# Reordering and pacing the loads of a kernel's first normalization, with a table load and the means moved ahead

### What is the reference?

```python
x = x + _L0_attn_ref(_layernorm(x), Wq, bq, Wk, bk, Wv, bv, Wo, bo)   # 16 heads of 64, rotary, causal
x = x + _L0_ffn_ref(_layernorm(x), w_gate, w_up, w_down)              # 1024 -> 2816 -> 1024

def _layernorm(x, axis=-1, eps=1e-5):
    m = jnp.mean(x, axis=axis, keepdims=True)
    v = jnp.var(x, axis=axis, keepdims=True)
    return (x - m) / jnp.sqrt(v + eps)

def _L0_ffn_ref(x, w_gate, w_up, w_down):     # fp4_linear: inputs AND weights
    gate = fp4_linear(x, w_gate)              # go through blockwise FP4
    y = fp4_linear(x, w_up)                   # quantize + dequantize
    h = jax.nn.silu(gate) * y
    return fp4_linear(h, w_down)
```

### What does the change do?

The loads of x tiles 0 and 1 become the first issues of SyncE, ahead of the identity and the mask; tiles 2 to 7 are issued each only when the tile two before it has landed; the biases for Q and K follow them. The first half of w_v is the first issue of GpSimd's queue; the biases bvs and bos and then the first Q and K weights follow it, the latter only once x tile 3 has landed. The first weight chunk (`w_load(0)`) is issued before the rotary tables; chunks 1 and 2 are issued in the loop's rounds 0 and 2 (all three in round 0 before). The second half of w_v and the second Q and K weights are issued once x tiles 15 and 13 have landed (7 before). A square root on one column stands first in ScalarE's list, behind the constants. `ln1_negm` of a pair of tiles stands ahead of `ln1_stats` of the tile after, and several modelled lags are changed.

```diff
--- before.py
+++ after.py
@@ -547,24 +547,20 @@
 
     with root, nc.Block() as block:
 
-        for t, src in ((idn, idn_h), (mneg, msk_h)):
-            idn_ld = dma("sync", sIDN, t[:], src)
-        bqk_ld = dma("sync", sBQ, bqk[:], bqk_h)
         wq_ld = {}
 
         def load_wqk(p, waits=()):
             wq_ld[p] = dma("gpsimd", sWQ[p % 2],
                            wqk[p % 2].ap().rearrange("p c n -> p (c n)"),
                            wqk_h[p], waits)
-        dma("gpsimd", sCST, bvs[:], bv_h)
-        cst = dma("gpsimd", sCST, bos[:], bo_h)
-
         def consts(v):
             v.memset(nb12[:], -12.0)
             v.memset(ones32[:], 1.0)
             v.memset(zero64[:], 0.0)
             return v.memset(ones1[:], 1.0)
         v_cst = dve(consts, [])
+        act((lambda c: c.activation(ri2[:, 0:1], ones32[:, 0:1], AFT.Sqrt)),
+            [(sDVE, v_cst)], cost=1.6)
 
 
         x_ld = {}
@@ -578,8 +574,10 @@
 
         def load_xa(t):
             w = [(sACT, a_norm[t - NXA])] if t >= NXA else []
+            if 2 <= t < NXA:
+                w = [(sX[t - 2], x_ld[t - 2])]
             x_ld[t] = dma("sync", sX[t % NXA], x_a[t % NXA][:], x_v[:, t, :],
-                          w, lag=6.0 + (2.0 * t if t < NXA else 0.0))
+                          w, lag=6.0 if t < 2 else 4.0)
 
         def ln1_stats(t):
             k = t % 2
@@ -766,8 +764,13 @@
                 q, q, s, Alu.add)), [(sDVE, v2)])
 
         rope_tb = {}
-        for t in range(NXA):
+        load_xa(0)
+        load_xa(1)
+        for t, src in ((idn, idn_h), (mneg, msk_h)):
+            idn_ld = dma("sync", sIDN, t[:], src)
+        for t in range(2, NXA):
             load_xa(t)
+        bqk_ld = dma("sync", sBQ, bqk[:], bqk_h)
         wv_ld = {}
         wv_v = wv_h.rearrange("p (c n) -> p c n", c=KC)
 
@@ -775,14 +778,19 @@
             n = slice(512 * h, 512 * h + 512)
             for c in (slice(0, 4), slice(4, 8)):
                 wv_ld[h] = dma("gpsimd", sWV[h], wv.ap()[:, c, n],
-                               wv_v[:, c, n], waits, lag=16.0)
+                               wv_v[:, c, n], waits, lag=12.0)
         load_wv(0)
-        load_wqk(0)
-        dma("sync", sTAB, cosb[:], cos_h, lag=20.0)
-        tab = dma("sync", sTAB, sinb[:], sin_h, lag=20.0)
+        dma("gpsimd", sCST, bvs[:], bv_h)
+        cst = dma("gpsimd", sCST, bos[:], bo_h)
+        load_wqk(0, [(sX[3], x_ld[3])])
+        w_load(0)
+        dma("sync", sTAB, cosb[:], cos_h, lag=8.0)
+        tab = dma("sync", sTAB, sinb[:], sin_h, lag=8.0)
 
         v2 = 0
         for t in range(-4, NT + 2):
+            if t % 2 == 0 and 0 <= t + 2 < NT:
+                vn = ln1_negm((t + 2) // 2, sq)
             if t + 4 < NT:
                 v2 = ln1_stats(t + 4)
             if 0 <= t < NT:
@@ -795,18 +803,16 @@
                 act_before([(sPE, p_tr[t])])
                 ln1_evac(t)
             if 0 <= t + 2 < NT:
-                if t % 2 == 0:
-                    vn = ln1_negm((t + 2) // 2, sq)
                 ln1_apply(t + 2, vn)
                 if t + 2 + NXA < NT:
                     load_xa(t + 2 + NXA)
             if t + 4 < NT and t % 2 == 1:
                 sq = ln1_rstd((t + 4) // 2, v2)
-            if t == 0:
-                for i in range(3):
-                    w_load(i)
-                load_wv(1, [(sX[7], x_ld[7])])
-                load_wqk(1, [(sX[7], x_ld[7])])
+            if t in (0, 2):
+                w_load(1 + t // 2)
+            if t == 6:
+                load_wqk(1, [(sX[5], x_ld[13])])
+                load_wv(1, [(sX[7], x_ld[15])])
             dve_until(sch.clock["tensor"])
         while act_tasks:
             act_until(1e9)
```

### Where does the old version spend its time?

The page is one execution under the profiler, slowest core; times in us unless marked ns, Lnnn a source line. Parts: engine busy times, 40 slices in busy tenths (PEclk is TensorE's granted clock), DMA queues, the critical chain, the costliest instruction groups (busy, mean ns, idle before and its releaser), DMA issues.

```text
span 1253.8 us, 18241 instructions; the slowest of 8 cores (1236.1 to 1253.8 us)
## 1 busy us (share of the span) xinstructions
PE 1071.3 (85%) x6120; PEld 457.4 (36%) x6120; DVE 1009.1 (80%) x1079; ACT 764.6 (61%) x1000; POOL 137.4 (11%) x229
## 2 busy tenths in 40 slices
PE   1798888988888888887896589999999999999996
PEld 1343333332332333322232234444444444444443
DVE  4597987688796999896865478888888988888875
ACT  3577878787787888887745444444444444444442
POOL 1001120111121110102311000000000000000000
PEclk9899999998998999987898879999999999999999
DMA  9957676857587584868899810000000000000000
GB/s 220 261 99 157 158 150 144 164 140 162 128 172 174 121 167 94 175 171 220 217 207 180 258 47 34 34 35 34 34 18 34 23 29 35 34 34 35 17 18 34
DMA packets 112508, 140.09 MB, mean 112 GB/s; under 512 B 79296, under 2 KB 83616, under 8 KB 111520
## 3 DMA queue, kind: packets, MB, share of 16 engines
q1 hardware_dynamic: 101008, 105.22, 35.1%
q0 software_dynamic: 9680, 27.40, 10.4%
q10 hardware_dynamic: 1728, 6.29, 1.7%
HBM read 96.29 MB, written 27.13 MB: 98 GB/s over the span
## 4 chain that ended last, share of the span: by engine, by line
PE 31%; DVE 25%; ACT 17%; issue 13%; DMA 10%; POOL 2%; SPq 1%; DVEq 0%; ACTq 0%; POOLq 0%
PE ps L692 8%; ACT PT L969 6%; PE ps L943 4%; PE ps L1001 4%; PE ps L1356 4%; DVE h_u L319 4%; DVE h_u L1387 4%; DMA wgT<-qq 3%; DVE sm_bm L302 3%; PE ps L663 3%; DVE h_y L337 3%; DVE h_u L332 3%; ACT h_y L324 2%; DMA dn<-den 2%; PE ps L991 2%
## 5 line engine op out<-in xcount | busy, mean ns | idle before, releaser
L969 ACT ACTIVATE PT<-ps,nb 128x1024 bf16<-128x1024 f32 (+1 forms) x320 | 304.3, 996 | 19.7 <-PE ps L950 8.7
L324 ACT ACTIVATE h_y<-h_u 128x1024 f32<-128x1024 f32 (+1 forms) x48 | 47.3, 986 | 245.7 <-DVE h_u L319 245.7
L1356 PE MATMUL ps<-wgT,xqT 128*128 128x512 bf16 (+1 forms) x768 | 172.3, 368 | 6.3 <-ACT h_u L1378 4.7
L1356 PE MATMUL ps<-wuT,xqT 128*128 128x512 bf16 (+1 forms) x768 | 169.7, 364 | 0.0
L1400 PE MATMUL ps<-wdT,hqT 128*128 128x512 bf16 x704 | 161.1, 381 | 6.3 <-ACT hqT L1329 6.3
L943 PE MATMUL ps<-qk 64*128 64x512 bf16 (+3 forms) x640 | 119.7, 366 | 46.0 <-ACT PT L969 32.7
L692 PE MATMUL ps<-xlT,wqk 128*128 128x512 bf16 x512 | 127.4, 394 | 28.9 <-ACT PT L969 28.1
L1001 PE MATMUL ps<-PT,vat 128*64 128x512 bf16 (+3 forms) x640 | 124.1, 387 | 0.3 <-ACT PT L969 0.2
L332 DVE SCALAR_TENSOR_TENSOR qx<-qy,qx 128x1024 f32<-128x1024 f32 (+1 forms) x68 | 80.8, 1189 | 40.6 <-ACT qy L324 40.5
L1356 PEld LDWEIGHTS ps<-wuT,xqT 128*128 128x128 bf16 x768 | 75.8, 99 | 79.3 <-issue 4.1
L1356 PEld LDWEIGHTS ps<-wgT,xqT 128*128 128x128 bf16 x768 | 74.0, 99 | 78.4 <-issue 11.0
(11 more groups left out here) (95 smaller groups left out, 1523.8 us busy)
## 6 DMA issues: line engine op xcount, KB each, us to landing
qx<-wu SPq DMA_DIRECT2D x22, 512.0 KB, 4.7
qx<-wg SPq DMA_DIRECT2D x22, 512.0 KB, 5.0
x_a<-x SPq DMA_DIRECT2D x16, 512.0 KB, 16.5
qx<-wd SPq DMA_DIRECT2D x16, 512.0 KB, 4.5
x_t<-x POOLq DMA_DIRECT2D x16, 512.0 KB, 14.2
out<-x_t SPq DMA_DIRECT2D x16, 512.0 KB, 2.6
sw<-qk SPq DMA_DIRECT2D x56, 128.0 KB, 2.4
rb<-rscr POOLq DMA_DIRECT2D x28, 256.0 KB, 4.5
```

The source lines that it names most:

```text
L969: exp_a[n] = act((lambda c: c.activation(PT[j].ap()[:, :, o:512], sc[:, :, o:512], AFT.Exp, bias=nb12.ap(), scale=0.125)), ws, cost=0.31 + ...
L1356: ins = te.matmul(bank[:, 0:cn], xqT[t % 2].ap()[:, kc, :], w.ap()[:, n0:n1, kc, :], start=(kc == 0), stop=(kc == KC - 1))
```

### How long did it take before?

| | us |
|---|---|
| time before, median of 3 (lowest, highest) | 1255.59 (1253.14, 1259.25) |
| span of the profiled execution, slowest core (fastest core) | 1253.8 (1236.1) |
| PE busy over the span | 1071.3 (85%) |
| DVE busy | 1009.1 (80%) |
| ACT busy | 764.6 (61%) |
| first exponential of attention starts | 97.90 |
| `x_a<-x`: 16 loads of 512 KB, median from issue to landing | 16.5 |
| `wv_b<-wv`: 4 loads, the same, over the first 110 us | 20.5 |
| DMA time of queue q1 (x, wd, tables) in the first 110 us | 59.8%, 17.12 MB |
| DMA time of queue q0 (w_v, wqk) in the first 110 us | 23.2%, 3.67 MB |

### Faster or slower?

Change in run time: -0.61%.

Over 20 runs each, the kernel with the change took 1249.14 us in the median (1242.5 to 1306.53), the kernel before 1259.24 us (1249.91 to 1321.59). The ratio of their times is 0.9939, 95% interval 0.991 to 0.9969: 0.6% faster. The medians include runs in which the cores of one die had a lower clock; the ratio leaves those out, so it is not the quotient of the medians.

What follows compares the result with a forecast made beforehand. The prediction took the first 98 us as limited by transfers at first, then TensorE. About 12 us gained by the first exponential, less about 3 us in attention, took 9 us off 1255.59: 1246 us, between 1235 and 1256.

Steps and rivals of the forecast that it cites:

- First transposes at 12 us: Start of TensorE's work: first transposes estimated at 12 us instead of 16.75, with x tile 0 and the means earlier.
- First V projection 7.5 us sooner: TensorE's first hole: w_v no longer shares its queue with eight unpaced x tiles; projection at 21 instead of 28.69 us.
- Four to five of the 6.28 us of the second hole gone: TensorE's hole before 45.94 us: first weight chunk lands ahead of x tile 8, second halves stop competing; 4 to 5 us gone.
- Twelve us at the first exponential: Start of attention: the first exponential comes about 12 us earlier, near 86 us.
- Three us taken back in attention: Attention: starts with one or two fewer quantized chunks while VectorE and TensorE are busy; about 3 us lost again.
- The rival named: Early stage: pacing leaves transfer holes, or VectorE waits for chunks; 6 us more stall, about 1262 us; slower, chance 0.10.

### Why was the prediction right, and where its sum was wrong?

The prediction was 1246 us in a range of 1235 to 1256, faster with 0.63; measured were 1249.14 us and a ratio of 0.9939 (0.991 to 0.9969), 7.7 us of 1255.59. Direction and range held. The sum behind it did not, term by term: it booked 12 us at the start of attention, where 6.1 came, and took back 3 us in attention, of which none were lost. The two errors cancelled in part, and so far the forecast of 9 us was luck.

**The cause.** In the first 98 us TensorE has two long holes, stretches in which it stands: one before its first V projection (6.21 us before 28.69 us in the kernel before), and a second one some tiles later (6.28 us before 45.94). The first exponential of attention came 6.1 us sooner in the mean over the cores (98.2 to 92.1 us), and it follows the second hole. From the end of that hole to the first exponential it took 51.1 us before and 43.7 after. With the changed kernel's lists of work it took 43.3 to 43.7 us whenever the hole ended: at 46.8 us with the pacing of x taken out, at 52.3 with the second halves of w_v and of the Q/K weights loaded early again.

Two parts of the change act there. One is the delay of those second halves until the x tiles have landed, which moves the end of the hole: with the delay undone the hole ended at 52.3 instead of 48.4 us and the first exponential came at 96.0; with the delay alone put into the old kernel the hole ended at 44.8 instead of 47.1, the first exponential came at 95.2 instead of 98.2, and the mean of the eight cores' spans fell by 5.7 us. The other is that the means of a pair of tiles stand ahead of the statistics of the next tile, which leaves TensorE less to do behind the hole: with that undone it took 53.2 us from there, the first exponential came at 95.0 us beside 91.8 with it, and the spans were 3.5 us longer (uncertain by 1.6). This second part is shown inside the changed kernel only: put alone into the old one, it made the scheduler move a chunk's reduction as well, and the first exponential came at 101.4 us.

**First transposes at 12 us: right, but nothing waited for them.** They started at 12.44 us. But TensorE then stood until 22.67 us, because the eviction of the first tile stands in ScalarE's list behind the root for tiles 2 and 3, and tile 3 was taken up at 18.05 only.

**First V projection 7.5 us sooner: about right, and not on the path.** The prediction had it wait for w_v, which it took to share a queue with eight x tiles (w_v is in q0 and x in q1; what they share is the 16 DMA engines). It came at 23.7 us in the mean instead of 29.9, 6.2 us sooner, and pacing of the x tiles brought 3.6 of that: with the pacing taken out it came at 27.2 us. But then the first exponential came at 90.0 us, sooner than with it, and the kernel was no slower. This was the step that failed: a hole early in a stage was booked as a gain, although a later hole in the same stage ends when transfers land, and collects what was won before it.

**Four to five of the 6.28 us of the second hole gone: wrong.** The hole grew, from 5.4 us in the mean over the cores to 7.2, and ended at 48.4 instead of 47.1 us. The reason the prediction gave for the old hole (a reduction that waits for its weight chunk in VectorE's list, with the means of tiles 6 and 7 behind it) held in kind for the new one: now the reduction of chunk 1 stands ahead of the statistics of tile 9. With that reduction moved back in the list, the hole fell to 3.1 us in the mean. The gain came in another form: by the time of the hole, TensorE has done one V projection with its bias, half a Q/K projection and one transposition more, 1.89 + 0.39 + 1.90 + 0.61 = 4.8 us of work, because tiles 6 and 7 no longer wait for tile 8 and chunk 0. Behind the hole it then stands less: 0.7 us up to the first exponential, 3.2 before. Together that is the 7.4 us less behind the hole, of which its later end takes 1.3.

**Twelve us at the first exponential: 6.1.** The gain at the first hole did not count, and the one at the second came as work moved ahead of it.

**Three us taken back in attention: none.** The prediction expected one or two quantized chunks fewer at its start. Four are finished at the first exponential in both kernels, 63 at the end of attention, and from the first exponential to the last it took 521.1 us before and 519.1 after. The lists are fixed when the program is built, and the last 897 of the 1079 instructions on VectorE are the same in both. A loss came where the list changes further: when the reduction of chunk 1 was moved back, attention began at 88.7 us, with three chunks finished, and the kernel was 0.5% slower than before (1.0048, 1.0008 to 1.0088).

**The rival named.** That pacing leaves the transfers worse off was right in kind: it cost some 2 us at the first exponential (92.1 with it, 90.0 without; in the old kernel 100.5 and 98.2). It was too small to turn the result.

**What stays open.** When the two kernels were timed again on another chip, the mean of the spans fell by 9.4 us, and the first exponential came 6.4 us sooner than in the one profile of the kernel before. The other 3 us lie behind it. The stretch from the first gate to the end took 533 to 534 us in both; the stretch between the last exponential and the first gate took 92.3 us before and 87.6 and 90.2 us in two executions after, but single cores vary there from 84 to 108 us, so that one execution each does not settle it. The parts of the change that were not tried alone (x ahead of the constants, the early table load, the first half of w_v first, the modelled lags) are not separated either. Undone one at a time, the delay and the means cost 3.9 and 3.2 us at the first exponential, and the pacing and the order of the chunk loads gave back 2.1 and 1.8; that adds up to 3.2 of the 6.1 us, so the rest belongs to the parts not tried or to how the parts work together.

### What carries over to other kernels?

Where a stage is fed by transfers that fill the engines, first find the last hole that ends with a transfer, and ask of each part of a change whether it moves that landing or moves work ahead of that hole; here, time won in an earlier hole was lost again there. Take bytes that nobody needs yet out of the way before ordering those that are needed: here that brought the start of attention 3 to 4 us forward, while pacing only moved the waiting and cost 2 us. In lists that are fixed at build time an early start need not be paid for later (none of it was here), but a reduction moved back in VectorE's list left one quantized chunk fewer at the start of attention, and that kernel was slower.

### What did the runs show of the hardware that was not expected?

Two queues of loads shared the 16 DMA engines, and pacing one of them handed its time to the other. With the pacing of x alone put into the old kernel, the two loads of the first half of w_v landed 11.0 and 17.2 us after their issue in the mean over the cores, 16.6 and 26.0 before; x tile 2 in turn landed at 17.0 instead of 13.7 us, tile 7 at 32.2 instead of 26.0, and weight chunk 0 at 45.8 instead of 43.7.

The loads of queue q0, which are read as f32 and written as bf16, used 38.0% of 45 us for 2.37 MB as the profile counts them (the bytes written), 7.2 us of all engines for each MB, while q1 used 3.2 us for each. Two things differ there, the conversion and the size of the packets: most of q0's are of 1024 bytes, most of q1's of 4096. Among packets of 4096 counted bytes alone the mean was 375 ns in q0 and 205 in q1 in the kernel before, 502 and 212 in the one after. So these loads cost about twice their counted bytes in other loads at equal packet size, and more with short packets, and taking them out of the way pays accordingly.

The cores were within 0.8 us of each other at the first exponential in the old kernel and spread over 5.2 us in the new one, with the same program and data sizes on each; in the second execution of the new one it was 2.7 us (90.4 to 93.1).
